# Flat rows on GpSimd instead of ScalarE, and two steps of the turn put elsewhere, in a fused GNN, attention and mixture-of-experts kernel

## The chip, the core and the metric

One core of a Trainium2 chip runs the whole program. The metric is the device time of one execution in microseconds (us). The kernel before took 1414.81 us, the median of three runs from 1413.39 to 1417.18 us.

## What is computed

The input is 128 graphs of 128 tokens with 128 features, and one 128x128 adjacency matrix for each graph. Cut to what matters, the reference computes:

```python
x1 = x + gnn(layernorm(x), adj)              # aggregate, 128->512, rms norm, silu, 512->128
y = layernorm(x1)
h = rmsnorm(y)                               # attention: 4 heads, 2 key/value heads, RoPE, causal
x2 = y + attention(h) @ wo.T
flat = rmsnorm(x2)                           # "flat" rows feed the router and the experts
weights = normalised top 2 of softmax(flat @ router_w.T)       # 8 experts
out = sum over e of weights[e] * (silu(flat @ w1[e].T) * (flat @ w3[e].T)) @ w2[e].T
result = x1 + x2 + out
```

## The kernel before, in words

There are two halves. The first half goes over 32 groups of four graphs (512 tokens, the 128 tokens of a graph on the partitions). It is a software pipeline written out by hand: every engine has one list of steps, `pipelined(engine, [(stage, step), ...])`, and each pass through the lists is called a turn. In turn i the stages work on different groups: Z on group i+1 (load, layernorm statistics, adjacency), A on group i (the GNN), B on group i-1 (queries, keys, values, scores), C on group i-2 (softmax, attention, x2, routing choice), D on group i-3 (the rows for the experts' lists). Turns 4 to 30 are a hardware loop on each engine, the others are written out. Within an engine the steps run in the order of its list; between engines only semaphores order them.

At the end of the first half each token's flat row is scattered to the list of its first and of its second expert in a tensor `sorted` in HBM, by GpSimd's indirect DMAs (L465, 8 in a turn). The second half takes the lists in 272 tiles of 128 rows, runs the expert's three matrices, and adds the results to the output by indirect DMAs (L483).

The steps around the change, by engine:

- VectorE's turn begins with `probsT_out_1` (C, L844): copies of the transposed probabilities of heads 0 and 1 out of PSUM. Then come `norm_2` (B, L796, four instructions that make `hn`; it waits for `rstd2_done` from GpSimd's L420), `sums_inverse` (L853), `gram_product` (L720), `stats_1` (L708, L714), `slots` (D, L920, a cast), `gates` (D, L886 to L896), `ms_out` (L726), `yT_out` (L859), `ropes_k` (B, L804, then two additions at L810 that write `kT`, each with both inputs in SBUF), `ropes_q` (L817), `x2_out` (C, L784 to L789), then `scale_hid_0` (L735) and the rest of the turn.
- GpSimd's turn: `tokens_step` (D, L414: waits until the eight scatters of the last turn have landed, adds 512 to the token numbers in `rows`, and signals `rows_free`), `sums_out` (D, L389, x1 += x2, 128x512), `rstd_1` (Z, L394 to L400), `rrms_1` (A, L405), `add_epsilon` (Z, L384, 128x512, adds epsilon's diagonal to the adjacency and signals `adj_ready`), `ratio_2` (B, L427 to L432), `ln_logits_out` (B, L438; it waits for VectorE's logits at L789), `scatter` (D, L465, eight indirect DMAs), `rstd_2` (A, L420; it waits for VectorE's variance at L774), `rrms_2` (C, L445 to L454).
- ScalarE's turn has `numerators` (D, L609), `flat_out` (D, L603: four activations of 128x128 that scale `x2` by `rrms2` into `rows`), `rsumT_out` (L589), `ln2_out` (L582), `norm_1` (Z, L516; it waits for `rstd1_done` from L400), `v_out` (L546), `rrms_out` (L523), the silus (L528) and `x2_squares` (L596).
- TensorE's `hn_turn` (L1124) waits for `hn_done` and for head 0's copy (`pT_done` at 2c+1); `attend` (L1181) waits for both copies (2c+2); after them come L1191, `mean_square` (L1077), `keys` (L1129), L1134, L1141, L1066, `spread` (L1087, waits for `v_done`) and `hidden_1` (L1098).
- SyncE's queue in a turn: the loads of the next group (L305, L307), which wait for `adj_ready`, and the store of the sums (L313), which waits for `xs_done` of L389.

Of the kernel before, what the change touches and what calls it, by code (L numbers as in the profile page):

```python
# [8 lines left out]
ALU = mybir.AluOpType  # L9
ACT = mybir.ActivationFunctionType  # L10
X_AXIS = mybir.AxisListType.X

BATCHES, TOKENS, DIM = 128, 128, 128
PER_GROUP = 4
# [49 lines left out]
def gnn_attention_moe(nc, t):  # L64
    ctx = ExitStack()
    with ctx:
        def sb(name, shape, dt=F32):
            return ctx.enter_context(nc.sbuf_tensor(name, shape, dt))
# [4 lines left out]
        def sem(name):  # L73
            return ctx.enter_context(nc.semaphore(name))


        def packed(name):

            sizes = [int(np.prod(shape)) for _, shape in PACKS[name]]
            tile = sb(f"{name}_pack", [128, sum(sizes)])  # L80
            views, at = [], 0
            for (_, shape), size in zip(PACKS[name], sizes):
                view = tile[:, at:at + size]
                views.append(view.rearrange("p (a b) -> p a b", a=shape[0]) if len(shape) == 2 else view)
                at += size
            return tile, views
# [79 lines left out]
        x2 = sb("x2", [128, PER_GROUP, DIM])  # L166
# [3 lines left out]
        rrms2 = sb("rrms2", [128, PER_GROUP])  # L170
        rows = sb("rows", [128, PER_GROUP, ROW])
# [49 lines left out]
        def S(name):  # L221

            if name not in sems:
                sems[name] = sem(name)
            return sems[name]
# [15 lines left out]
        def pipelined(eng, steps, last_steps=None, once=None):  # L241

            lag = {"Z": 1, "A": 0, "B": -1, "C": -2, "D": -3}

            def turn(i, fixed, steps=steps):
                for stages, step in steps:
                    groups = {s: i + lag[s.upper()] for s in stages}  # L250
                    if fixed:
                        groups = {s: g if 0 <= g < GROUPS else None for s, g in groups.items()}
                    missing = [s for s, g in groups.items() if g is None]
                    if len(missing) < len(groups) and not any(s.isupper() for s in missing):
                        step(*groups.values())
            for i in range(-1, 4):
                if once and i in once:
                    once[i]()
                turn(i, True)
            with eng.Fori(4, GROUPS - 1) as i:  # L260
                turn(i, False)
            turn(GROUPS - 1, True)
            for i in range(GROUPS, GROUPS + 3):
                turn(i, True, last_steps or steps)
# [17 lines left out]
        def since(n, first):  # L282

            return not isinstance(n, int) or n >= first

        def x1_of(g, lo=0, hi=COLS):
            return xs[:, bass.ds(g, 1), lo:hi].rearrange("p g n -> p (g n)")
# [76 lines left out]
        def _(pool):  # L364
# [16 lines left out]
            def add_epsilon(z):  # L381
# [2 lines left out]
                pool.tensor_tensor(adj_eps[:], adj_in[:], eps_ident[:].unsqueeze(1).to_broadcast([128, PER_GROUP, 128]),  # L384
                                   ALU.add).then_inc(S("adj_ready"), 1)

            def sums_out(d):
                pool.wait_ge(S("x2_done"), d + 1)
                pool.tensor_tensor(x1_of(d), x1_of(d), x2[:].rearrange("p b c -> p (b c)"), ALU.add  # L389
                                   ).then_inc(S("xs_done"), 1)  # L390
# [67 lines left out]
            def scatter(d):  # L458
# [4 lines left out]
                for k in range(CHOICES):  # L463
                    for n in range(PER_GROUP):
                        pool.indirect_dma_start(t["sorted"][:],  # L465
                                                bass.IndirectOffsetOnAxis(ap=slot[:, n, k:k + 1], axis=0),
                                                rows[:, n, :], None).then_inc(scattered[n][k], 16)

            pipelined(pool, [("D", tokens_step), ("D", sums_out), ("Z", rstd_1), ("A", rrms_1),
                             ("Z", add_epsilon), ("B", ratio_2), ("B", ln_logits_out), ("D", scatter), ("A", rstd_2),  # L470
                             ("C", rrms_2)],

                      [("D", tokens_step), ("D", sums_out), ("B", ratio_2), ("B", ln_logits_out), ("D", scatter), ("C", rrms_2)],
                      once={0: gnn_weights})


# [18 lines left out]
        def _(act):  # L495
# [100 lines left out]
                    act.activation(x2_sq[:], x2[:, n, :], ACT.Square, accum_out=ss2[:, n:n + 1]  # L596
                                   ).then_inc(S("ss2_done"), 1)

            def flat_out(d):
                act.wait_ge(S("rrms2_done"), d + 1)  # L600
                act.wait_ge(S("rows_free"), d)
                for n in range(PER_GROUP):
                    last = act.activation(rows[:, n, 0:DIM], x2[:, n, :], ACT.Copy, scale=rrms2[:, n:n + 1])  # L603
                last.then_inc(S("flat_done"), 1)

            def numerators(d):
                act.wait_ge(S("exponents_done"), d + 1)
                act.wait_ge(S("gates_done"), d)
                act.activation(numer8[:], exponents[:], ACT.Exp).then_inc(S("numer_done"), 1)  # L609

            pipelined(act, [("C", exps_1), ("A", agg_out), ("C", exps_2), ("C", probsT_out), ("C", rsum_widen), ("B", hnT_out),
                            ("D", numerators), ("D", flat_out), ("C", rsumT_out), ("C", ln2_out), ("Z", norm_1), ("B", v_out), ("A", rrms_out),
                            ("A", silus_1), ("C", x2_squares), ("A", silus_2)], once={1: other_weights})


# [35 lines left out]
        def _(dve):  # L651
# [188 lines left out]
            def probsT_out(c, heads):  # L840
                for h in heads:
                    dve.wait_ge(S("pT_psum"), 4 * c + h + 1)
                    dve.wait_ge(S("y_psum"), c)
                    dve.tensor_copy(probsT[:, h, :], pb[1 + h][:]).then_inc(S("pT_done"), 1)  # L844

            def probsT_out_1(c):
                probsT_out(c, range(2))

            def sums_inverse(c):

# [65 lines left out]
            def slots(d):  # L916
# [2 lines left out]
                dve.wait_ge(S("rows_free"), d)  # L919
                dve.tensor_copy(slot[:], slot_f[:]).then_inc(S("slot_done"), 1)  # L920

            pipelined(dve, [("C", probsT_out_1), ("B", norm_2), ("C", sums_inverse), ("A", gram_product),
                            ("Z", stats_1), ("D", slots), ("D", gates), ("A", ms_out), ("C", yT_out), ("B", ropes_k),
                            ("B", ropes_q), ("C", x2_out), ("A", scale_hid_0), ("B", q_sum), ("A", scale_hid_1), ("C", choose),
                            ("A", scale_hid_2), ("C", ranked), ("B", maxes_1), ("A", x1_first), ("B", maxes_2),
# [47 lines left out]
            for n in range(2):  # L973
                of_table = table_diag[:, n, :].rearrange("p (k n) -> p k n", k=CHOICES)
                for c in range(TABLE_COLS):
                    lo, hi = 128 * c, min(128 * c + 128, TILES_PER_CHOICE)
                    last = dve.tensor_tensor(of_table[:, :, lo:hi],
                                             ident[:, 0:hi - lo].unsqueeze(1).to_broadcast([128, CHOICES, hi - lo]),
                                             table_cols[:, n, :, c:c + 1].to_broadcast([128, CHOICES, hi - lo]), ALU.mult)
# [399 lines left out]
```

## Time and profile before

| what | value |
|---|---|
| median of three runs | 1414.81 us |
| the profiled execution's own time | 1414.34 us |
| its span in the profile | 1412.5 us |
| first half (groups) | up to about 810 us of the span |
| second half (expert tiles) | from about 810 us to the end |
| busy over the span: TensorE, ScalarE, GpSimd, VectorE | 93%, 78%, 72%, 68% |

The profile page gives busy times of each engine and the costliest groups of instructions; the trace behind it gives every instruction with its start. In the timeline view, neighbouring instructions of one line are merged: "x2" after the shapes says that two are in the row, and the second number is then the time from the first one's start to the last one's end. The bracket at the end is the idle time of the engine before the instruction, with what ended it.

### The profile page before, as it was taken

How to read it: one execution, taken by the hardware profiler on the slowest of the kernel's cores; microseconds unless marked ns; L12 is line 12 of the kernel's file. 1: busy time of each engine (PE TensorE's matmuls, PEld its weight loads, DVE VectorE, ACT ScalarE, POOL GpSimd, SP SyncE). 2: the span in 40 equal slices, each digit the busy share in tenths (PEclk: the TensorE clock that was granted, in tenths of full speed). 3: DMA queues.
4: the chain of work that ended last, by engine and by line, in shares of the span. 5: the costliest groups of instructions: out<-in, count | busy, mean ns of one | idle time of the engine just before them, and what ended most of it. 6: DMA issues, size and time to landing. Idle time of an engine off the chain costs nothing.

```text
span 1412.5 us, 43941 instructions
## 1 busy us (share of the span) xinstructions
PE 1319.0 (93%) x11338; PEld 1097.6 (78%) x11339; DVE 957.2 (68%) x3184; ACT 1100.2 (78%) x2961; POOL 1022.0 (72%) x1148
## 2 busy tenths in 40 slices
PE   6999999999999999999998399999999999999996
PEld 4676666666666666666665299999999999999996
DVE  4889898989898989898988434444444444444443
ACT  2698989898988898989897477777777777777774
POOL 2367777777777777777776757777777677777776
PEclk9999999999999999999999599999999999999999
DMA  2711111111111111111111244444444444444443
GB/s 102 240 54 62 51 62 51 62 51 62 51 62 51 61 51 61 52 61 52 60 38 38 71 62 63 61 63 61 64 60 62 74 64 61 63 61 62 63 62 39
DMA packets 124754, 90.11 MB, mean 64 GB/s; under 512 B 17328, under 2 KB 111664, under 8 KB 124464
## 3 DMA queue, kind: packets, MB, share of 16 engines
q0 software_dynamic: 47360, 35.16, 17.6%
q1 hardware_dynamic: 76496, 53.36, 12.7%
q10 hardware_dynamic: 864, 1.19, 0.2%
q8 instruction: 14, 0.23, 0.1%
q14 instruction: 20, 0.16, 0.0%
HBM read 41.88 MB, written 47.78 MB: 63 GB/s over the span
## 4 chain that ended last, share of the span: by engine, by line
PE 55%; DVE 18%; issue 13%; ACT 7%; POOL 4%; DVEq 2%; DMA 1%; ACTq 0%; POOLq 0%; SPq 0%
PE pb L1240 13%; PE pb L1245 12%; PE pb L1253 6%; PE pa L1253 6%; PE pa L1113 5%; DVE hid L735 3%; ACT x_sq L596 3%; DVE rope_q L817 3%; ACT hid L528 2%; PE pb L1129 2%; PE pb L1181 2%; PE pa L1262 2%; PE pa L1077 2%; DVE xs L751 2%; POOL sorted L465 2%
## 5 line engine op out<-in xcount | busy, mean ns | idle before, releaser
L483 POOL DMA_INDIRECT out<-rope_q,token x272 | 423.2, 1556 | 169.8 <-issue 126.6
L628 ACT ACTIVATE hid<-w13e,attention_pack 128x768 f32 x272 | 254.3, 935 | 142.5 <-issue 133.3
L990 DVE TENSOR_TENSOR probsT<-pb,probsT 128x384 f32<-128x384 f32 x272 | 151.7, 558 | 285.5 <-ACT probsT L643 281.6
L465 POOL DMA_INDIRECT sorted<-rows,slot x256 | 252.6, 987 | 91.6 <-issue 88.4
L1240 PE MATMUL pb<-tokT,hid 128*128 128x128 f32 x1632 | 231.3, 278 | 1.2 <-ACT tokT L635 1.0
L1245 PE MATMUL pb<-tokT,hid 128*128 128x128 f32 x1632 | 227.6, 276 | 0.0
L1240 PEld LDWEIGHTS pb<-tokT,hid 128*128 128x128 f32 x1632 | 205.1, 193 | 6.3 <-issue 2.2
L1245 PEld LDWEIGHTS pb<-tokT,hid 128*128 128x128 f32 x1632 | 205.1, 193 | 0.0
L554 ACT ACTIVATE probs<-pb,neg_max 128x128 f32<-128x128 f32 x512 | 182.6, 405 | 3.6 <-DVE neg_max L831 3.2
L643 ACT ACTIVATE probsT<-pb 128x384 f32<-128x384 f32 x272 | 128.4, 472 | 2.5 <-PE pb L1240 2.5
L1113 PEld LDWEIGHTS pa<-gnn_pack,hid 128*128 128x128 f32 x1024 | 116.7, 192 | 12.1 <-ACT hid L528 12.1
L1113 PE MATMUL pa<-gnn_pack,hid 128*128 128x128 f32 x1024 | 122.8, 278 | 3.2 <-ACT hid L528 0.9
L554 ACT ACTIVATION_READ_ACCUMULATOR probs<-pb,neg_max 128x1 f32 x512 | 125.0, 244 | 0.0
L1253 PE MATMUL pb<-w2e,probsT 128*128 x816 | 113.4, 275 | 0.6 <-DVE probsT L990 0.6
L1253 PE MATMUL pa<-w2e,probsT 128*128 x816 | 113.4, 275 | 0.1
L528 ACT ACTIVATE hid<-hid,gnn_pack 128x512 f32<-128x512 f32 x128 | 88.6, 714 | 25.1 <-DVE hid L735 22.9
L1253 PEld LDWEIGHTS pb<-w2e,probsT 128*128 128x128 f32 x816 | 101.8, 192 | 0.8 <-issue 0.8
L1253 PEld LDWEIGHTS pa<-w2e,probsT 128*128 128x128 f32 x816 | 101.8, 192 | 0.3 <-issue 0.3
L735 DVE SCALAR_TENSOR_TENSOR hid<-pa,early_pack,rrms_cols 128x512 f32<-128x512 f32 x128 | 92.9, 745 | 8.4 <-PE pa L1098 5.7
L1162 PEld LDWEIGHTS pb<-early_pack,probs 128*128 128x128 f32 x512 | 57.0, 143 | 45.5 <-ACT probs L554 45.5
L635 ACT COPY tokT<-pa 128x128 f32<-128x128 f32 x272 | 72.4, 266 | 24.0 <-PE pa L1262 6.4
L1162 PE MATMUL pb<-early_pack,probs 128*128 128x128 f32 x512 | 77.5, 285 | 11.5 <-ACT probs L554 11.2
(200 smaller groups left out, 2706.6 us busy)
## 6 DMA issues: line engine op xcount, KB each, us to landing
probs<-sorted SPq DMA_DIRECT2D x272, 66.0 KB, 1.9
xs<-in_x SPq DMA_DIRECT2D x32, 256.0 KB, 2.6
adj_in<-in_adj SPq DMA_DIRECT2D x32, 256.0 KB, 2.8
out<-xs SPq DMA_DIRECT2D x32, 256.0 KB
out<-rope_q,token POOLq DMA_INDIRECT x272, 3.3
sorted<-rows,slot POOLq DMA_INDIRECT x256, 2.3
w13e<-in_w13e SPq DMA_DIRECT2D x1, 3072.0 KB, 13.7
out<-zero_rows SPq DMA_DIRECT2D x1, 2048.0 KB
```

The source lines that it names most:

```text
L465: pool.indirect_dma_start(t["sorted"][:], bass.IndirectOffsetOnAxis(ap=slot[:, n, k:k + 1], axis=0), rows[:, n, :], None).then_inc(scatter ...
L483: pool.indirect_dma_start(t["out"][:], bass.IndirectOffsetOnAxis(ap=token[:, u:u + 1], axis=0), expert_out[:, u, :], None, compute_op=ALU. ...
L554: last = act.activation(probs[:, h, n * 128:(n + 1) * 128], pb[1 + h][:, n * 128:(n + 1) * 128], ACT.Exp, bias=neg_max[:, h, n:n + 1], acc ...
L628: act.activation(w13[:, u % 2, :], w13e[:, bass.ds(expert, 1), :].rearrange("p e n -> p (e n)"), ACT.Copy, scale=norm2[:, 0:1]).then_inc(S ...
L643: act.activation(act_g[:, u % 2, :], pb[u % 2][:, 0:HID_WIDE], ACT.Silu).then_inc(S("g_done"), 1)
L735: dve.scalar_tensor_tensor(hid[:, c, :], pa[c % 2][:], b1g[:, c:c + 1], rrms_cols[:], ALU.add, ALU.mult).then_inc(S("scaled_done"), 1)
L990: dve.tensor_tensor(hhT[:, u % 2, :], pb[2 + u % 2][:, 0:HID_WIDE], act_g[:, u % 2, :], ALU.mult).then_inc(S("hh_done"), 1)
L1113: last = pe.matmul(pa[n // 2][:, cols(n % 2)], hid[:, c, cols(n)], w2g[:, c, :], start=False, stop=(n % 2 == 1 and c == GNN_CHUNKS - 1))
L1162: last = pe.transpose(pb[1 + h][:, cols(n)], probs[:, h, cols(n)], ident[:])
L1240: last = pe.matmul(pb[u % 2][:, cols(c)], w13[:, u % 2, cols(c)], tokT[:, u % 2, :], start=True, stop=True)
L1245: last = pe.matmul(pb[2 + u % 2][:, cols(c)], w13[:, u % 2, cols(HID_CHUNKS + c)], tokT[:, u % 2, :], start=True, stop=True)
L1253: last = pe.matmul((pb[4], pa[2])[u % 2][:, 0:DIM], hhT[:, u % 2, cols(c)], w2e[:, bass.ds(e, 1), c, :].rearrange("p e n -> p (e n)"), sta ...
```

## The change

The step `flat_out` is taken from ScalarE's list and written as one GpSimd instruction of 128x512, with `rrms2` broadcast along the features; GpSimd does it in front of `sums_out`. On GpSimd `ratio_2` is put in front of `add_epsilon`. On VectorE head 1's copy leaves the front of the turn and stands behind `sums_inverse`.

```diff
+            def flat_out(d):                                        # gpsimd
+                pool.wait_ge(S("rrms2_done"), d + 1)
+                if since(d, 1):
+                    pool.wait_ge(S("rows_free"), d)
+                pool.tensor_tensor(rows[:, :, 0:DIM], x2[:], rrms2[:].unsqueeze(2).to_broadcast([128, PER_GROUP, DIM]),
+                                   ALU.mult).then_inc(S("flat_done"), 1)

-            pipelined(pool, [("D", tokens_step), ("D", sums_out), ("Z", rstd_1), ("A", rrms_1),
-                             ("Z", add_epsilon), ("B", ratio_2), ("B", ln_logits_out), ("D", scatter), ("A", rstd_2),
+            pipelined(pool, [("D", tokens_step), ("D", flat_out), ("D", sums_out), ("Z", rstd_1), ("A", rrms_1),
+                             ("B", ratio_2), ("Z", add_epsilon), ("B", ln_logits_out), ("D", scatter), ("A", rstd_2),
                              ("C", rrms_2)],
-                      [("D", tokens_step), ("D", sums_out), ("B", ratio_2), ...
+                      [("D", tokens_step), ("D", flat_out), ("D", sums_out), ("B", ratio_2), ...

-            def flat_out(d):                                        # scalar
-                act.wait_ge(S("rrms2_done"), d + 1)
-                act.wait_ge(S("rows_free"), d)
-                for n in range(PER_GROUP):
-                    last = act.activation(rows[:, n, 0:DIM], x2[:, n, :], ACT.Copy, scale=rrms2[:, n:n + 1])
-                last.then_inc(S("flat_done"), 1)
-                            ("D", numerators), ("D", flat_out), ("C", rsumT_out), ...
+                            ("D", numerators), ("C", rsumT_out), ...

+            def probsT_out_0(c):                                    # vector
+                probsT_out(c, range(1))
             def probsT_out_1(c):
-                probsT_out(c, range(2))
+                probsT_out(c, range(1, 2))
-            pipelined(dve, [("C", probsT_out_1), ("B", norm_2), ("C", sums_inverse), ("A", gram_product),
+            pipelined(dve, [("C", probsT_out_0), ("B", norm_2), ("C", sums_inverse), ("C", probsT_out_1), ("A", gram_product),
```

## Rows read from the trace of the kernel before

**Rows 1.** Windows: stretch, then busy us and count of each engine, TensorE's clock, DMA
```profile
100.00:738.00 638.00, 601.95 (x5198) 426.78 (x5196) 574.99 (x1949) 567.75 (x1818) 505.07 (x731) 1.00 0.17 56
...
860.00:1400.00 540.00, 538.88 (x4772) 534.26 (x4770) 243.22 (x753) 394.63 (x753) 390.52 (x251) 1.00 0.46 62
```

**Rows 2.** Waits of VectorE, ScalarE, GpSimd, 100 to 780 us: total, times, longest
```profile
DVE xs L751 <- PE pa L1113: 15.4, 28, 0.6
...
ACT rrms_cols L523 <- PE pb L1087: 28.4, 28, 1.0
...
POOL minus_mean L397 <- POOL var L394: 4.3, 27, 0.2
```

**Rows 3.** Timeline of VectorE, one turn from 408.25, and the turn's start before it
```profile
384.69 1.29 DVE L844 COPY probsT<-pb 128x512 f32<-128x512 f32 x2 [0.35 <-issue]
...
408.25 1.29 DVE L844 COPY probsT<-pb 128x512 f32<-128x512 f32 x2 [0.35 <-issue]
409.45 1.11 DVE L796 TENSOR_SCALAR hn<-xs,mv,rstd 128x128 f32 x4
...
412.56 0.30 DVE L920 CAST slot<-slot_f 128x8 int32<-128x8 f32 x1
412.77 0.17 DVE L886 TENSOR_REDUCE gate_sums<-numer 128x4 f32<-128x32 f32 x1
...
415.46 2.37 DVE L810 TENSOR_TENSOR kT<-rope_k 64x512 f32<-64x512 f32 x2
...
419.89 0.74 DVE L735 SCALAR_TENSOR_TENSOR hid<-pa,early_pack,rrms_cols 128x512 f32<-128x512 f32 x1
```

**Rows 4.** Timeline of GpSimd in the same turn
```profile
407.92 1.04 POOL L420 TENSOR_TENSOR rstd<-var,minus_half 128x4 f32<-128x4 f32 x1 [0.46 <-DVE var L774]
...
411.55 1.28 POOL L389 TENSOR_TENSOR xs<-xs,x 128x512 f32 x1
412.78 0.21 POOL L394 TENSOR_TENSOR var<-mv,ln_eps 128x4 f32<-128x4 f32 x1
...
415.52 1.76 POOL L384 TENSOR_TENSOR adj_eps<-adj_in,eps_ident 128x512 f32<-128x512 f32 x1
417.24 0.65 POOL L427 TENSOR_TENSOR var_rstd<-var,rstd 128x4 f32<-128x4 f32 x1
...
420.11 0.24 POOL L438 TENSOR_TENSOR ln_logits<-v,ratio 128x32 f32<-128x32 f32 x1 [0.67 <-DVE logits L789]
```

**Rows 5.** Timeline of VectorE and GpSimd in the next turn, where GpSimd came late
```profile
432.60 1.04 POOL L420 TENSOR_TENSOR rstd<-var,minus_half 128x4 f32<-128x4 f32 x1
433.88 1.11 DVE L796 TENSOR_SCALAR hn<-xs,mv,rstd 128x128 f32 x4 [0.79 <-POOL rstd L420]
436.14 1.28 POOL L389 TENSOR_TENSOR xs<-xs,x 128x512 f32 x1
436.99 0.46 DVE L920 CAST slot<-slot_f 128x8 int32<-128x8 f32 x1
437.36 0.17 DVE L886 TENSOR_REDUCE gate_sums<-numer 128x4 f32<-128x32 f32 x1
439.89 2.37 DVE L810 TENSOR_TENSOR kT<-rope_k 64x512 f32<-64x512 f32 x2
454.48 0.96 POOL L465 DMA_INDIRECT sorted<-rows,slot  x1 [0.30 <-issue]
```

**Rows 6.** Timeline of VectorE and GpSimd, last turns, which have no L384
```profile
745.74 1.39 DVE L810 TENSOR_TENSOR kT<-rope_k 64x512 f32<-64x512 f32 x2
784.68 1.27 POOL L389 TENSOR_TENSOR xs<-xs,x 128x512 f32<-128x512 f32 x1
784.83 1.14 DVE L920 CAST slot<-slot_f 128x8 int32<-128x8 f32 x1 [2.47 <-POOL rows L414]
```

**Rows 7.** Timeline of ScalarE in the turn from 408.25
```profile
411.99 1.27 ACT L603 ACTIVATE rows<-x,rrms 128x128 f32<-128x128 f32 x4
...
418.70 0.59 ACT L523 COPY rrms_cols<-pb 128x512 f32<-128x512 f32 x1 [1.01 <-PE pb L1087]
```

More of the change, by code:

```diff
@@ L467, in scatter @@
                                                 rows[:, n, :], None).then_inc(scattered[n][k], 16)
-            pipelined(pool, [("D", tokens_step), ("D", sums_out), ("Z", rstd_1), ("A", rrms_1),
-                             ("Z", add_epsilon), ("B", ratio_2), ("B", ln_logits_out), ("D", scatter), ("A", rstd_2),
+            pipelined(pool, [("D", tokens_step), ("D", flat_out), ("D", sums_out), ("Z", rstd_1), ("A", rrms_1),
+                             ("B", ratio_2), ("Z", add_epsilon), ("B", ln_logits_out), ("D", scatter), ("A", rstd_2),
                              ("C", rrms_2)],
-                      [("D", tokens_step), ("D", sums_out), ("B", ratio_2), ("B", ln_logits_out), ("D", scatter), ("C", rrms_2)],
+                      [("D", tokens_step), ("D", flat_out), ("D", sums_out), ("B", ratio_2), ("B", ln_logits_out), ("D", scatter), ("C", rrms_2)],
                       once={0: gnn_weights})
@@ L611, in _ @@
             pipelined(act, [("C", exps_1), ("A", agg_out), ("C", exps_2), ("C", probsT_out), ("C", rsum_widen), ("B", hnT_out),
-                            ("D", numerators), ("D", flat_out), ("C", rsumT_out), ("C", ln2_out), ("Z", norm_1), ("B", v_out), ("A", rrms_out),
+                            ("D", numerators), ("C", rsumT_out), ("C", ln2_out), ("Z", norm_1), ("B", v_out), ("A", rrms_out),
                             ("A", silus_1), ("C", x2_squares), ("A", silus_2)], once={1: other_weights})
```

## The prediction

> **What bounds the kernel now.** I read the windows first [rows 1]. From 860 us on TensorE is busy 538.88 of 540 us; the change touches nothing there. All of the question lies in the first half, where in 638 us VectorE is busy 575, ScalarE 568 and GpSimd 505. The turn is very regular: VectorE's turn starts at 384.69 and 408.25, a period of 23.56 us [rows 3], and 27 such turns lie between 102 and 738 us.
>
> The waits [rows 2] say who holds the turn. ScalarE waits 1.0 us in every turn at L523 (28.4 us in 28), GpSimd 0.46 at L420 and 0.67 at L438 [rows 4]; VectorE's longest regular wait is 0.55 us at L751 (15.4 us in 28), and that one ends with work that VectorE itself released earlier. So VectorE's own order is the loop, and the timeline [rows 3] shows it without a gap worth naming from 408.25 to past L735. ScalarE has slack behind the step that is removed, GpSimd a little.
>
> Inside VectorE's turn one thing is not work. The two additions at L810 take 2.37 us; where no L384 runs they take 1.39 [rows 3, 6]. GpSimd's L384 begins at 415.52, just behind the first addition: it takes 1.76 us where L389 with the same width takes 1.28, and the second addition starts only as it ends [rows 3, 4]. So they hold each other up: VectorE loses 2.37 - 1.39 = 0.98 us a turn. The same hold shows at the cast L920: 1.14 us in the drain, where it starts inside L389 (784.68 to 785.95) and ends with it [rows 6], 0.30 and 0.46 in ordinary turns [rows 3, 5].
>
> **Part 1, four activations off ScalarE.** 1.27 us a turn goes [rows 7]. It frees nothing on the path: what follows it (L589, L582, L516, L546) leads to L523, which waits 1.0 us for TensorE already [rows 2]. Gain taken: 0. If ScalarE were the bound it would be 1.27 a turn (rival D).
>
> **Part 2, `ratio_2` ahead of `add_epsilon`.** No instruction is added. L384 no longer meets L810: VectorE -0.98 us a turn. L384 itself gets back 1.76 - 1.28 = 0.48 and L427 some 0.45 (0.65 where L394, of the same size, takes 0.21) [rows 4]. `adj_ready` comes about 4 us later, so SyncE's two loads issue at about 421 and not 417; they land in under 3 us and are wanted in the next turn, so this costs nothing.
>
> **Part 3, head 1's copy behind `sums_inverse`.** Nothing is added, but what stood behind the copy moves up only until the next wait. `hn` needs L420: in the late turn L796 started 433.88 - 432.60 = 1.28 us after L420 did [rows 5]. So `hn` can start at 407.92 + 1.28 = 409.20, not at 409.45 [rows 3, 4]: 0.25 earlier, not the 0.64 of a copy, and GpSimd's L420 is now directly in VectorE's path. The copy then comes in behind: L720, the statistics and L920 are 0.62 - 0.25 = 0.37 later, L920 at 412.93. TensorE's keys come some 0.3 us earlier, but VectorE's queue is not ready for them. Gain by itself: at most the 0.15 us of pauses that part 4 counts.
>
> **Part 4, one GpSimd product.** The trace has none with this broadcast. L389, 128x512 with two inputs, takes 1.28 us [rows 4]; that is the nearest row and I take it. L384's 1.76 would be the upper end, but its excess is the hold of L810. The lower end: L394's four columns take 0.21 and L438's 32 take 0.24 [rows 4], a slope of some 1.4 ns a column (0.20 to 0.24 over 28), which for 512 columns gives about 0.93. GpSimd's queue then reads: where L389 began, at 411.55, the product first waits for L414's signal, 0.15 us by what L397 waits for L394 (4.3 us in 27, [rows 2]), and begins at 411.70; `sums_out` at 412.93 (L389 to L394 is 1.23, [rows 4]), ending at 414.21; everything behind is 1.38 later.
>
> Now two 512-wide instructions stand back to back on GpSimd where VectorE wants L920, due at 412.93. The second takes the place of the first: L920 ends 0.03 after the 512-wide instruction does, L886 starts 0.09 before that (437.42, 437.45, 437.36 in [rows 5]). So L886 starts at 414.21 + 0.03 - 0.09 = 414.15, not 412.77: **+1.38**. If L920 is first, the same hold falls on the gates behind it, L887, L890 and L896, whose two inputs both lie in SBUF like L810's. From L886 to L810 it is 2.53 us when no pause lies between (437.36 to 439.89, [rows 5]), 2.69 now: -0.15. L810 starts 1.23 later, at 416.69.
>
> The SBUF page of the Trainium skill (SBUF — State Buffer, Who interferes with whom) says the same of both: the port pair that VectorE shares with GpSimd is locked for a whole instruction, and a copy in a two-port mode or an instruction with two SBUF inputs that comes second waits. It also says that an instruction with at most one SBUF input outside those modes does not contend, which would speak against rival C below.
>
> The later steps: ScalarE's L516 waits for L400, 1.38 later, while the queue in front of it is 1.27 shorter; `v` and L523 come up to 0.4 later, an estimate from how far L400 then trails. L523, 418.70 to 419.29 now [rows 7], ends by 419.7, before L735 (419.89 plus the delay) [rows 3]. L427 and L428 now meet L810 and lose 0.45 and 0.55 on GpSimd; VectorE loses nothing by them.
>
> **The sum.** VectorE: +1.23 - 0.98 = +0.25 us a turn. GpSimd must fit too: in the late turn it needed 455.44 - 432.60 = 22.84 us from L420 to the end of the scatter [rows 5]. Take off the waits that vanish (0.67 at L438, some 0.35 at L384, 0.45 at L427), add 1.23 + 0.15 for the product and its wait and 1.0 at L427 and L428: 23.75, against 23.56. So GpSimd, which had a microsecond to spare, is full as well, and the two agree on +0.2 to +0.25. 27 turns: +6.75. The last four turns have no L384 to win from and pay the longer hold, about 1.15 each, on a chain that runs through L920, the gates and the scatter: +4.6. The first turns with L384 and no lists win about 1.0. Together +10.4 on the profiled execution's 1414.34 us (its span is 1412.5, the rest lies around it): 1424.7; the median of the runs is 0.5 above that execution: **1425**.
>
> **Rivals.** A, faster: the lists' cast gets in between the two wide instructions (412.93 against 412.93 is a tie) and the gates, of at most eight columns, are not held. For it: no row shows so small an instruction with two inputs beside a wide one. Against: L810 was held for its whole length. VectorE then gains 0.98 - 0.11 = 0.87; GpSimd, no longer meeting L810, needs 22.76. The turn is 0.80 shorter; 27 turns less 21.6, the head's 1.0 against the tail: 1393.
>
> B, no change: the product takes 0.93. Both loops lose 0.35 of the burden: -0.10 a turn, -2.7, tail +3.2, head -1.0: 1414.
>
> C, slower still: L384, now at about 419.65 to 420.9, meets L735 at 420.1, which has a column of constants and one tile in SBUF. If that counts as two inputs, L735 waits up to 0.65 more: 27 turns, +17, 1441. It decides as soon as a 0.74 us L735 is seen longer.
>
> D, ScalarE held the turn: 1.27 in 31 turns, 1375. The waits at L523 speak against it. That the change does nothing at all would need the product to be hidden and L384 to meet something as long as L810; that is B's time.
>
> **How the numbers follow.** Forecast 0.50, A 0.22, B 0.13, C 0.10, D 0.05. The forecast's own range is 1417 to 1433 (0 to 0.35 us a turn, tail 3 to 6 us, and the product's 1.28 up to 0.1 more). Both signs hold weight, so the full range goes down to A: 1392 to 1434; outside are C, D and the lower part of A. A measurement here tells 0.3%, about 4 us, from nothing. Faster: A and D, 0.27. Within: B and the forecast's lower edge, 0.18. Slower: 0.55.
>
> **What would show it.** Right: L810 back at 1.39, L920 or one of the gates at over 1 us in every turn, L420 without its 0.46 us wait, a period near 23.8, four L603 gone and ScalarE's waits at L589, L516 and L523 grown. Wrong: a period under 23.3; L920 and the gates short (A); a product under 1.1 us (B); an L735 over 1 us (C). The second half must be as long as before.

## The result: 0.4% faster, where slower was forecast

The changed kernel takes 1407.43 us, the median of four runs (1407.08 to 1409.3), against 1414.74 for the kernel before on the same chip: a ratio of 0.9956, with a 95% interval of 0.9944 to 0.9968, and 7.3 us less. The forecast was 1425. The profiled execution of the changed kernel was the slowest of its four, 1409.3 us with a span of 1407.5, so the two profiles are 5.0 us apart and not 7.3.

Its windows, with the columns of [rows 1], now from 100 to 730 us and in the second half:

```profile
100.00:730.00 630.00, 603.03 (x5190) 426.47 (x5188) 564.11 (x1948) 534.77 (x1706) 522.61 (x757) 1.00 0.17 56
852.00:1392.00 540.00, 538.81 (x4770) 534.16 (x4769) 243.21 (x753) 395.54 (x754) 390.50 (x252) 1.00 0.48 63
```

The second half is what it was. ScalarE lost its four activations a turn (1706 instructions in these 630 us, 1818 in the 638 us before), GpSimd took the work over. One turn of VectorE, to be held against [rows 3]:

```profile
403.68 0.69 DVE L844 COPY probsT<-pb 128x512 f32<-128x512 f32 x1 [0.34 <-issue]
404.62 1.11 DVE L796 TENSOR_SCALAR hn<-xs,mv,rstd 128x128 f32 x4 [0.26 <-POOL rstd L427]
...
408.36 0.94 DVE L923 CAST slot<-slot_f 128x8 int32<-128x8 f32 x1
409.21 0.17 DVE L889 TENSOR_REDUCE gate_sums<-numer 128x4 f32<-128x32 f32 x1
...
411.50 1.39 DVE L810 TENSOR_TENSOR kT<-rope_k 64x512 f32<-64x512 f32 x2
412.92 1.29 DVE L817 TENSOR_TENSOR rope_q<-pb,attention_pack 128x512 f32<-128x512 f32 x2
...
415.08 0.75 DVE L735 SCALAR_TENSOR_TENSOR hid<-pa,early_pack,rrms_cols 128x512 f32<-128x512 f32 x1
...
426.95 0.69 DVE L844 COPY probsT<-pb 128x512 f32<-128x512 f32 x1 [0.34 <-issue]
```

And GpSimd in the same turn, to be held against [rows 4]. Line numbers past 386 have grown by 7 on GpSimd and on ScalarE (up to L603), and by 3 on TensorE and on VectorE's lines past 843: L889 is the old L886, L923 the old L920, L1101 the old L1098:

```profile
403.35 1.04 POOL L427 TENSOR_TENSOR rstd<-var,minus_half 128x4 f32<-128x4 f32 x1 [0.42 <-DVE var L774]
...
407.01 1.04 POOL L391 TENSOR_TENSOR rows<-x,rrms 128x512 f32<-128x512 f32 x1
408.00 1.26 POOL L396 TENSOR_TENSOR xs<-xs,x 128x512 f32 x1
...
411.95 0.29 POOL L434 TENSOR_TENSOR var_rstd<-var,rstd 128x4 f32<-128x4 f32 x1
412.20 0.74 POOL L435 TENSOR_TENSOR minus_mean<-zeros,mv 128x4 f32<-128x4 f32 x1
...
414.28 1.27 POOL L384 TENSOR_TENSOR adj_eps<-adj_in,eps_ident 128x512 f32<-128x512 f32 x1
415.51 0.24 POOL L445 TENSOR_TENSOR ln_logits<-v,ratio 128x32 f32<-128x32 f32 x1
```

What these rows show: the turn is 23.27 us (403.68 to 426.95) and was 23.56. L810 is back at 1.39 us, because L384 now runs at 414.28, behind it. The price is at L923: it starts 0.36 us after the addition L396 did, which stands right behind the wide product, and ends with it (409.30 against 409.26). So the gates, the small instructions from L889 on, begin 5.53 us after the turn's start; it was 4.52 [rows 3].

The waits from 100 to 780 us (total, times, longest), of VectorE, ScalarE and GpSimd:

```profile
DVE hn L796 <- POOL rstd L427: 9.0, 29, 1.3
...
ACT rsumT L596 <- PE pa L1194: 32.7, 30, 2.3
ACT rrms_cols L530 <- PE pb L1090: 28.4, 28, 1.0
ACT ln L523 <- POOL shift L407: 17.2, 27, 0.7
...
POOL rstd L427 <- DVE var L774: 11.1, 27, 0.4
```

ScalarE spends what it was relieved of waiting, 1.1 us each time for TensorE at L596 (the old L589) and 0.6 for GpSimd at L523 (the old L516); at L530 (the old L523) it waits 1.0 us as before. GpSimd still waits 0.4 us a turn at L427: it is not full.

**Where the 5 us between the profiles are.** `hn` of the loop's first turn starts 1.0 us earlier (102.0 against 103.0). From there to the last `hn`, 28 turns on, it takes 652.1 us where it took 659.5: 7.4 less. The drain, from the last `hn` to the first adding DMA of the second half, takes 62.2 us (754.1 to 816.3) where it took 59.2 (762.4 to 821.6): 3.0 more. Together that is 5.3 less by the unrounded times. The second half then lasts as long as before, 582.4 us against 582.3, between the first and the last of these:

```profile
L490 POOL DMA_INDIRECT out<-rope_q,token x272: 1553/1557/1607, 816.3 to 1398.7; - x136
```

### The profile page after: what moved, and what is told of

Same layout as the page of the kernel before. It is cut to its first block, busy times and chain, and to the rows that moved or that the text cites. A ratio compares the mean times of both kernels' runs of the same rounds, so it can differ in the third digit from the quotient of the medians.

```text
span 1407.5 us, 43844 instructions
## 1 busy us (share of the span) xinstructions
PE 1320.0 (94%) x11338; PEld 1098.0 (78%) x11339; DVE 946.7 (67%) x3184; ACT 1062.4 (75%) x2833; POOL 1045.7 (74%) x1180
## 4 chain that ended last, share of the span: by engine, by line
PE 43%; POOL 36%; issue 14%; DVE 3%; POOLq 1%; ACT 1%; DMA 1%; SPq 1%; DVEq 0%; ACTq 0%
POOL sorted L472 15%; PE pb L1243 13%; PE pb L1248 12%; PE pb L1256 6%; PE pa L1256 6%; POOL xs L396 2%; POOL rstd L427 2%; POOL rstd L405 2%; POOL rrms L457 2%; PE pa L1265 2%; POOL rrms L412 2%; POOL ln_rstd L436 2%; POOL adj_eps L384 1%; POOL out L490 1%; PE pa L1116 1%
## 5 line engine op out<-in xcount | busy, mean ns | idle before, releaser
L472 POOL DMA_INDIRECT sorted<-rows,slot x256 | 257.0, 1004 | 81.4 <-issue 78.9
L535 ACT ACTIVATE hid<-hid,gnn_pack 128x512 f32<-128x512 f32 x128 | 88.6, 714 | 17.9 <-DVE hid L735 17.4
L735 DVE SCALAR_TENSOR_TENSOR hid<-pa,early_pack,rrms_cols 128x512 f32<-128x512 f32 x128 | 93.0, 746 | 11.3 <-PE pa L1101 6.1
```

The source lines that it names most:

```text
L472: pool.indirect_dma_start(t["sorted"][:], bass.IndirectOffsetOnAxis(ap=slot[:, n, k:k + 1], axis=0), rows[:, n, :], None).then_inc(scatter ...
L735: dve.scalar_tensor_tensor(hid[:, c, :], pa[c % 2][:], b1g[:, c:c + 1], rrms_cols[:], ALU.add, ALU.mult).then_inc(S("scaled_done"), 1)
```

## The experiments

Eleven kernels ran, each timed in five rounds against the kernel before. That one measured 1414.4 us beside runs 1 to 4, 1413.85 beside runs 5 to 8 and 1414.85 beside runs 9 to 11. The turn is worked out from the starts of L720 (L722 in run 10), which runs once a turn, 27 times in the loop: the mean turn is the last minus the first start over 26, the usual turn is the median of the 26. In every profile one turn at about 430 us is 0.4 to 1.1 us longer than the usual one, and run 10 has a second (24.45 and 24.84). Just ahead of it GpSimd's second scatter starts 1.1 to 2.0 us after the first has ended, and 0.3 us in other turns; why, no run shows. Turns that the text compares are the usual ones.

| kernel | us | ratio to before, interval | L720 in the loop, first and last | mean turn | usual turn |
|---|---|---|---|---|---|
| before | 1414.74 | | 104.2, 717.7 | 23.60 | 23.56 |
| the change | 1407.43 | 0.9956 [0.9944, 0.9968] | 103.7, 710.0 | 23.32 | 23.28 |
| 1: `ratio_2` alone | 1405.68 | 0.9941 [0.9929, 0.9953] | 104.0, 710.4 | 23.32 | 23.30 |
| 2: the copy alone | 1413.86 | 1.0 [0.9991, 1.0008] | 104.7, 717.7 | 23.58 | 23.53 |
| 3: the product alone | 1432.91 | 1.0134 [1.0118, 1.015] | 104.5, 734.6 | 24.23 | 24.19 |
| 4: `ratio_2` and the copy | 1405.08 | 0.9935 [0.9923, 0.9947] | 103.7, 709.6 | 23.30 | 23.28 |
| 5: product and `ratio_2` | 1408.28 | 0.9958 [0.9945, 0.9971] | 104.0, 710.7 | 23.34 | 23.30 |
| 6: run 1, query sum earlier | 1395.99 | 0.987 [0.9853, 0.9887] | 102.2, 700.8 | 23.03 | 23.00 |
| 7: the change, query sum earlier | 1416.25 | 1.0018 [1.001, 1.0027] | 102.5, 716.8 | 23.63 | 23.60 |
| 8: the change, sums later | 1410.95 | 0.9976 [0.9968, 0.9985] | 103.4, 710.9 | 23.37 | 23.33 |
| 9: run 6, logits' step earlier | 1399.8 | 0.9892 [0.9876, 0.9909] | 104.0, 704.0 | 23.08 | 23.05 |
| 10: the change, product in halves | 1411.82 | 0.9978 [0.9968, 0.9989] | 103.7, 712.9 | 23.43 | 23.33 |
| 11: run 7, logits' step earlier | 1422.08 | 1.0048 [1.0034, 1.0062] | 103.9, 721.1 | 23.74 | 23.71 |

**Runs 1 to 4** take the change apart.

Run 1, only the order of two steps on GpSimd:

```diff
-                             ("Z", add_epsilon), ("B", ratio_2), ("B", ln_logits_out), ...
+                             ("B", ratio_2), ("Z", add_epsilon), ("B", ln_logits_out), ...
```

> The kernel before with only ratio_2 put ahead of add_epsilon; flat rows stay on ScalarE. Theory T (VectorE's order paces the turn, and TensorE's L1098 caps what it can win, since L735 cannot start before about 11.3 us after VectorE's turn began, against 11.64 now): the two additions at L810 take 1.39 us, but the turn is only some 0.34 us shorter, about -10 us in all, 1405, and L735 now waits for TensorE. Rival V (VectorE alone paces it): -0.98 us a turn, about -27 us, 1388. Rival S (the whole change's gain came from ScalarE's relief): no change.

It gives 8.7 us, all of the change's gain and a little more. VectorE saves 0.98 us a turn at L810 (2.37 to 1.39) and the turn gets only 0.26 shorter. The rest goes in waits for TensorE: some 0.2 ahead of L784, which starts as L1066 ends, and most of it at L735, where VectorE did not wait before.

```profile
388.70 1.39 DVE L810 TENSOR_TENSOR kT<-rope_k 64x512 f32<-64x512 f32 x2
...
392.91 0.75 DVE L735 SCALAR_TENSOR_TENSOR hid<-pa,early_pack,rrms_cols 128x512 f32<-128x512 f32 x1 [0.49 <-PE pa L1098]
```

Run 2, only the place of head 1's copy:

```diff
-            pipelined(dve, [("C", probsT_out_1), ("B", norm_2), ("C", sums_inverse), ("A", gram_product),
+            pipelined(dve, [("C", probsT_out_0), ("B", norm_2), ("C", sums_inverse), ("C", probsT_out_1), ("A", gram_product),
```

> The kernel before with only head 1's copy put behind sums_inverse. Theory T: hn waits 0.26 us for L420, what stands behind is at most 0.37 us later, and the pauses in front of L726 and L804 (0.4 us together) take that up: 0 within 0.1 us a turn, 1412 to 1418. Rival C (this placement is where the gain lies, by earlier keys on TensorE): -0.3 us a turn, about -8 us.

Nothing, within 0.1%. `hn` starts a quarter of a microsecond earlier, now behind GpSimd's L420, and L810 keeps its 2.37 us.

Run 3, only the product: `flat_out` on GpSimd ahead of `sums_out`, with both placements as before.

```diff
-            pipelined(pool, [("D", tokens_step), ("D", sums_out), ...
+            pipelined(pool, [("D", tokens_step), ("D", flat_out), ("D", sums_out), ...
-                            ("D", numerators), ("D", flat_out), ("C", rsumT_out), ...
+                            ("D", numerators), ("C", rsumT_out), ...
```

> The kernel before with only the flat rows moved to GpSimd, in front of sums_out; add_epsilon stays ahead of ratio_2. Theory T: the lists' cast or the gates are held about 0.9 us, and L384, pushed 1.1 us, still meets L810, which comes later too: +0.6 us a turn, about +17 us, 1432. Rival S (ScalarE's relief is the gain): about -7 us. Rival P (the push alone takes L384 away from L810): about -8 us, like the whole change.

It costs 18.5 us. The timeline of VectorE and GpSimd in one turn shows the hold one place further on than in the changed kernel, at a gate of four columns, and the collision at L810 still there:

```profile
396.80 0.19 DVE L920 CAST slot<-slot_f 128x8 int32<-128x8 f32 x1
397.00 1.21 DVE L887 TENSOR_TENSOR gate_sums<-numer 128x4 f32<-128x4 f32 x1
400.29 2.40 DVE L810 TENSOR_TENSOR kT<-rope_k 64x512 f32<-64x512 f32 x2
395.93 1.04 POOL L391 TENSOR_TENSOR rows<-x,rrms 128x512 f32<-128x512 f32 x1
396.93 1.26 POOL L396 TENSOR_TENSOR xs<-xs,x 128x512 f32 x1
400.88 1.27 POOL L384 TENSOR_TENSOR adj_eps<-adj_in,eps_ident 128x512 f32<-128x512 f32 x1
```

The turn is 0.63 us longer (24.19 against 23.56): where VectorE has nothing to spare, the hold is paid.

Run 4, both placements, with the four activations left on ScalarE:

> The kernel before with both placements, flat rows stay on ScalarE. Theory T: like the first kernel of this call, -0.3 us a turn within 0.1, about -9 us, 1405; it beats the whole change by a little, or equals it, because the flat product on GpSimd gives nothing and holds VectorE. Rival S: no change. Rival V: about -27 us.

It is at 1405.08, and its turn at 23.28 like the changed kernel's. So beside `ratio_2` the product costs nothing in the turn, and what it costs in all, 2.3 us, lies in the drain (59.1 us here, from 753.7 to 812.8, and 62.2 in the changed kernel). By the profiles of all versions the drain takes 58.3 to 59.2 us without the product and 60.1 to 62.2 with it; the changed kernel's profile is at the upper end. The timeline says why the turn is no longer. This is run 4:

```profile
380.41 0.69 DVE L844 COPY probsT<-pb 128x512 f32<-128x512 f32 x1 [0.35 <-issue]
...
387.60 1.39 DVE L810 TENSOR_TENSOR kT<-rope_k 64x512 f32<-64x512 f32 x2
389.02 1.29 DVE L817 TENSOR_TENSOR rope_q<-pb,attention_pack 128x512 f32<-128x512 f32 x2
...
391.81 0.75 DVE L735 SCALAR_TENSOR_TENSOR hid<-pa,early_pack,rrms_cols 128x512 f32<-128x512 f32 x1 [0.49 <-PE pa L1101]
```

From the turn's start to L810 it is 7.19 us here and 7.82 in the changed kernel: the hold makes VectorE 0.63 late. To L735 it is 11.40 in both. Run 4 loses the 0.63 in pauses and in the wait for TensorE at L735, the changed kernel loses it at the cast, held by GpSimd's L396. Time that an engine would otherwise spend waiting is its slack.

**Runs 5 to 8.** Run 5 is the whole change with the copy back at the front of the turn:

> The whole change without the copy's new place. Theory T: the lists' cast or a gate is held about 1 us whatever the copy does, hn no longer waits for L427, and L735 starts where it does in the whole change: 0 within 0.1 us a turn against the whole change, 1405 to 1410. Rival C (the copy's place is part of the gain once the flat rows are on GpSimd): 0.25 us a turn slower, about 1414.

1408.28, within the interval of the change: the copy's place is worth nothing here either.

Run 6 is run 1, with the query sum (L824) moved ahead of the first L735, into the wait for TensorE:

```diff
-                            ("B", ropes_q), ("C", x2_out), ("A", scale_hid_0), ("B", q_sum), ("A", scale_hid_1), ("C", choose),
+                            ("B", ropes_q), ("C", x2_out), ("B", q_sum), ("A", scale_hid_0), ("A", scale_hid_1), ("C", choose),
```

> The kernel before with ratio_2 ahead of add_epsilon, and on VectorE q_sum ahead of scale_hid_0, so that the 0.49 us in which L735 waits for TensorE's L1098 is filled by the addition of the queries. Theory T (TensorE's L1098 took back two thirds of the 0.98 us): up to 0.45 us a turn less than with ratio_2 alone, 1393 to 1396. Rival (the wait at L735 is slack and ScalarE or TensorE's L1113 paces the turn behind it): no change from ratio_2 alone, 1405.

1395.99: 17.9 us faster than the kernel before beside it, and 11.4 faster than the change; of all versions it is the best. The wait at L735 is gone, though L824 runs beside L384 and takes 0.96 us for 0.68:

```profile
385.84 1.27 POOL L384 TENSOR_TENSOR adj_eps<-adj_in,eps_ident 128x512 f32<-128x512 f32 x1
386.70 0.96 DVE L824 TENSOR_TENSOR rope_q<-rope_q 128x512 f32<-128x512 f32 x1
```

Run 7 is the same move in the changed kernel:

> The whole change with q_sum ahead of scale_hid_0. Theory T: VectorE waits only 0.13 us for L1101 in the whole change, since its hold at L923 has eaten the rest of the slack, so there is at most 0.13 us a turn to win: 1403 to 1408. Rival (the order of q_sum is itself worth something): as much as in the kernel before this one of the call.

A miss, and the most useful of the runs: 1416.25, 20 us above run 6 and above the kernel before. The expectation saw that only 0.13 us of slack was left to fill, but not what the move costs: L824 now runs beside L384 and takes 1.15 us for 0.68. The turn is 0.32 longer than the changed kernel's, which is about this 0.47 less the 0.13. Against run 6 the hold at the cast is paid as well: L810 is 7.82 us from the turn's start (7.21 in run 6) and L735 12.35 (11.74 in run 6), and the turns differ by 0.60 (23.60 and 23.00). Of these 0.61 at L810 a pause that run 6 has ahead of L784 takes up 0.19, and L824 adds as much again, 1.15 against 0.96:

```profile
393.54 1.27 POOL L384 TENSOR_TENSOR adj_eps<-adj_in,eps_ident 128x512 f32<-128x512 f32 x1
394.20 1.15 DVE L824 TENSOR_TENSOR rope_q<-rope_q 128x512 f32<-128x512 f32 x1
```

Run 8 takes the two wide instructions apart, in the changed kernel:

```diff
-            pipelined(pool, [("D", tokens_step), ("D", flat_out), ("D", sums_out), ("Z", rstd_1), ("A", rrms_1),
+            pipelined(pool, [("D", tokens_step), ("D", flat_out), ("Z", rstd_1), ("D", sums_out), ("A", rrms_1),
```

> The whole change with sums_out put between rstd_1 and rrms_1 on GpSimd, so that two wide instructions no longer stand back to back. Theory T: L923 falls from 0.94 to about 0.3 us and no gate is held; L735 then waits for TensorE as with the placements alone: 1404 to 1407. Rival G (GpSimd's fuller queue, not the hold, is what the product costs): 1407 to 1409, with L427 and hn waiting as in the whole change.

A miss of another kind. The cast is free (0.14 us), as expected, but the wide addition now stands where VectorE does `kT`:

```profile
387.29 1.27 POOL L396 TENSOR_TENSOR xs<-xs,x 128x512 f32 x1
387.89 1.91 DVE L810 TENSOR_TENSOR kT<-rope_k 64x512 f32<-64x512 f32 x2
```

The hold was moved from the cast to L810, and the turn is 0.05 longer, not shorter. But this hold is not what is paid, for L735 still waits for TensorE behind it:

```profile
392.11 0.75 DVE L735 SCALAR_TENSOR_TENSOR hid<-pa,early_pack,rrms_cols 128x512 f32<-128x512 f32 x1 [0.15 <-PE pa L1101]
```

What changed is GpSimd's queue: it now waits 0.46 us at L401 for VectorE's statistics, its wait at L427 falls from 0.42 to 0.06, and `hn` comes 0.04 later (0.99 us after the turn's start, 0.94 in the changed kernel). That is rival G's mechanism, though the time lies above its range.

**Runs 9 to 11.** Run 9 is run 6 with `ln_logits_out` ahead of `add_epsilon`, so that L384 comes after the query sum; run 11 is the same edit in run 7:

```diff
-                             ("B", ratio_2), ("Z", add_epsilon), ("B", ln_logits_out), ("D", scatter), ...
+                             ("B", ratio_2), ("B", ln_logits_out), ("Z", add_epsilon), ("D", scatter), ...
```

> Ratio_2 and the query sum in their new places as in the run before, and ln_logits now ahead of add_epsilon on GpSimd, so that L384 should come after the query sum. T (VectorE sets the turn there, and each hold of it counts in full): L824 back from 0.96 to 0.68 us, 0.28 a turn, about 7.5 us, 1388 to 1390. Rival U (GpSimd, whose scatter comes later by a wait for the logits, then sets it): its idle time of 0.67 us ahead of rstd_2 vanishes and hn comes later, 1394 to 1399.

> The whole change, the query sum ahead of scale_hid_0, and ln_logits ahead of add_epsilon. In the run without the last edit (1416.25) L824 took 1.15 us for 0.68 beside L384. T1 (that hold is what kept the query sum's new place from paying): L824 at 0.68, 0.47 a turn less, about 1403 to 1405. T2 (the hold at the cast and gates now counts in full, and L824 is only part): the turn gets 0.2 to 0.5 shorter, 1403 to 1411, and stays 10 us or more above the run without the product (1396). U (GpSimd is full and its later scatter sets the turn): 1414 or more.

In both the query sum is back at 0.68 us, and in both it does not pay: 1399.8 and 1422.08, as the rival U said (run 9 comes out just above the end of its range). GpSimd now waits for the logits with L384 behind that wait, here in run 11, and its next turn starts late; VectorE waits for it at `hn`:

```profile
386.57 1.11 DVE L796 TENSOR_SCALAR hn<-xs,mv,rstd 128x128 f32 x4 [0.78 <-POOL rstd L427]
...
397.11 0.56 POOL L445 TENSOR_TENSOR ln_logits<-v,ratio 128x32 f32<-128x32 f32 x1 [0.83 <-DVE logits L789]
```

So run 7's loss at L824 could not be had back in this way. That run 7 stands 20.3 us above run 6 (19.0 by their profiles) is the longer turn and the drain: 27 turns of 0.60 are 16.2 us, and the drain takes 60.8 us (761.1 to 821.9) against 58.5 (744.6 to 803.1).

Run 10 is the change with a dearer product, in two instructions of 128x256:

```diff
-                pool.tensor_tensor(rows[:, :, 0:DIM], x2[:], rrms2[:].unsqueeze(2).to_broadcast([128, PER_GROUP, DIM]),
-                                   ALU.mult).then_inc(S("flat_done"), 1)
+                for n in range(0, PER_GROUP, 2):
+                    last = pool.tensor_tensor(rows[:, n:n + 2, 0:DIM], x2[:, n:n + 2, :],
+                                              rrms2[:, n:n + 2].unsqueeze(2).to_broadcast([128, 2, DIM]), ALU.mult)
+                last.then_inc(S("flat_done"), 1)
```

> The whole change with the wide product in two halves, two instructions of 128x256: some 0.2 us longer in all (1.24 against 1.04), close to the price that the forecast took. T (the hold ahead of the gates has by now used up the slack ahead of L735, which is down to about 0.1 us): sums_out 0.2 later, gates and L735 0.1 to 0.2 later, 27 turns and a drain of four: +3 to +6 us on the change, 1410 to 1414. Rival (slack is left, the price of the product does not matter): 1407. The forecast's own reckoning for a product of 1.28 was 1425.

```profile
384.28 1.18 POOL L392 TENSOR_TENSOR rows<-x,rrms 128x256 f32<-128x256 f32 x2
385.63 1.09 DVE L925 CAST slot<-slot_f 128x8 int32<-128x8 f32 x1
```

The halves take 1.18 and not the 1.24 expected, 0.14 more than the one product, the cast is held for as much more (1.09), and L810 and L784 start 0.14 later. L735 does not: it is at 11.41 us from the turn's start (380.95), where the changed kernel had 11.40. From L784 to L735 it took 0.96 us there and takes 0.82 here, so the changed kernel still had some 0.13 us of slack, and the dearer product just uses it up. What does come later is TensorE's second L1098 (here L1103), which waits for the logits: 0.29 us, and 0.15 in the changed kernel.

```profile
391.54 0.55 DVE L786 TENSOR_TENSOR x<-pa,ln 128x384 f32<-128x384 f32 x1
392.36 0.74 DVE L737 SCALAR_TENSOR_TENSOR hid<-pa,early_pack,rrms_cols 128x512 f32<-128x512 f32 x1
392.50 1.13 PE L1103 MATMUL pa<-agg,gnn_pack 128*128 128x512 f32 x2 [0.29 <-DVE logits L791]
```

The usual turn is 0.05 longer, a third of the product's 0.14. The time is 4.4 us above the change, in the expected range; 27 turns of 0.05 are 1.4 of it. The profiled execution is only 0.9 above the change's, with 1.5 in its second long turn and a drain 2.1 shorter, so where the other 3 us lie is not shown.

## Why the prediction was wrong

**The step that failed is the size of the hold in Part 4.** Its mechanism was right: two wide GpSimd instructions stand back to back, VectorE's cast falls inside the second, and the gates wait. The forecast put VectorE 1.23 us late at L810. It was 0.61 (7.82 from the turn's start; it was 7.21 [rows 3]). Against a gain of 0.98 that turns the sign. The 0.62 come from three terms:

- the product: taken at 1.28, the duration of L389; measured 1.04, 0.24 less. The lower end of 0.93 was closer.
- the product's start: 3.45 us into the turn forecast, 3.33 measured, 0.12 less, most of it at L457 in front of it, which took 1.11 us as L450 in the turn read for the forecast and takes 1.01 here.
- the pauses between the gates and L810: 0.15 forecast from the late turn [rows 5], 0.40 measured (2.69 to 2.29). The forecast took that late turn as one without pauses; it still had 0.07 ahead of L726 and 0.16 ahead of L804, which both read what TensorE writes. Where VectorE comes a whole microsecond late, all it needs is there.

With the measured hold the forecast's own sum is 0.61 - 0.98 = -0.37 a turn on VectorE.

**What the sum left out** is TensorE's bound ahead of L735. The forecast looked for other bounds at ScalarE's L523, which it found out of the way, and at GpSimd, which it found full; that VectorE would wait for L1098 was not among its steps. The kernel before shows it already, in the turn of [rows 3]:

```profile
411.27 1.08 PE L1181 MATMUL pb<-probsT,v 128*32 128x128 f32 x32
418.50 1.02 PE L1098 MATMUL pa<-agg,gnn_pack 128*128 128x512 f32 x2
```

The first L1098 ends at 419.52, 11.27 us into the turn, and L735 started at 11.64. Where VectorE waits for it (runs 1, 4 and 8), L735 starts at 11.40 to 11.45. So with TensorE's order as it is, L735 could come some 0.2 us earlier and no more. Of the 0.98, run 1 gets 0.26 and loses the rest waiting. This works in both directions: it takes most of the gain, and it makes the hold of 0.63 us free (run 4 against the change) with 0.13 to spare (run 10). Run 3 and run 7 show the hold's price where there is no such slack: 0.63 and 0.60 a turn.

How much of the miss each made: on the profiled execution the forecast was 1424.7 and the measured time 1409.3, 15.4 less. The turns make 14.1 of it (forecast 6.75 more, measured 7.4 less) and the drain 1.6. In a single turn the miss is 0.53 (forecast +0.25, measured -0.28): the hold makes -0.62, TensorE's bound +0.13. The other 2.2 us of the 17.6 lie between single executions: the profiled one is 1.9 above the median of its four, where the forecast put it 0.3 below.

Point by point:

- L810 back at 1.39 us, and L384 at 1.27 for 1.76: as forecast. It is the whole gain, and run 1 has it alone.
- The signs named beforehand: the period is not near 23.8 us but, at 23.28, just under the 23.3 that was to show the forecast wrong; the product is under 1.1 us, as in B; GpSimd keeps 0.42 of its 0.46 us wait at the old L420. ScalarE's waits at the old L589 and L516 grew; at the old L523 it stayed 1.0 us.
- L920 held in every turn: as forecast, but for 0.94 us in the loop and not for over 1. Rival A needed gates that are not held; run 3 (L887 at 1.21) and the drain below refute that. A tie between cast and addition, as the forecast had it, did not come: the product's shorter price put the addition 0.36 ahead.
- `hn` 0.95 us behind the first copy: 0.94. Worth nothing by itself: run 2.
- The four activations worth 0: right. Run 4, with them on ScalarE, is no slower than the change, and rival D's 39 us are nowhere.
- GpSimd full at 23.75 us a turn: wrong. It waits 0.42 in 23.28, so it needs 22.86. Beside the product's 0.24, the two small instructions behind `rrms_1` lose less to L810 (0.29 and 0.74 where they take 0.20 and 0.19 alone, a loss of 0.64 where the forecast had 1.0), and the gap ahead of the scatter shrinks from 0.62 to 0.28. Runs 9 and 11, which give GpSimd a wait of 0.8 to 1.0 us, do make it the bound.
- The head 1.0 us shorter: 1.0. The drain 4.6 longer: 3.0. A last turn, VectorE and GpSimd:

```profile
777.76 0.17 DVE L923 CAST slot<-slot_f 128x8 int32<-128x8 f32 x1 [2.32 <-POOL rows L421]
777.94 0.93 DVE L890 TENSOR_TENSOR gate_sums<-numer 128x4 f32<-128x4 f32 x1
778.90 1.19 DVE L893 SCALAR_TENSOR_TENSOR gate_sums<-gate_sums 128x4 f32<-128x4 f32 x1
777.80 1.04 POOL L391 TENSOR_TENSOR rows<-x,rrms 128x512 f32<-128x512 f32 x1
778.80 1.26 POOL L396 TENSOR_TENSOR xs<-xs,x 128x512 f32<-128x512 f32 x1
```

  Here the cast slips in ahead, and two gates are held, one under each wide instruction: 0.78 and 1.03 us over their usual 0.15 and 0.16, where before the cast lost 0.97 (1.14 for 0.17, [rows 6]). That is 0.84 a turn in the last two turns. In the two before them the gates wait for ScalarE, the first gate is held less, and it is 0.3 and 0.5: together some 2.5 of the 3.0.
- Rival C, L735 held by L384: the first L735 runs from 415.08 inside L384 (414.28 to 415.55) and takes 0.75 us, as ever. Refuted, in the way that the Trainium skill has it (SBUF — State Buffer, Who interferes with whom): outside the two-port modes an instruction with at most one input in SBUF does not contend. The trace agrees with 0.75 us, if L735's tile counts as an input there and its column of constants does not. The same section of the Trainium skill says that with two inputs in SBUF the one that comes second waits. The trace agrees, with L824 in runs 6 and 7 (0.96 and 1.15 us for 0.68) and a gate of four columns (1.21 for 0.15 in run 3). The cast L923 is held with one input, 0.94 us; by that section of the Trainium skill a cast is among the operations that can enter a two-port mode.
- Rival B, no change by a product of 0.93: its reckoning of the burden was the nearest to what the product did, but its result, no change, is not what happened, for it had neither the pauses nor TensorE's bound.

One thing is shown only in part: what sets the start of L1098 on TensorE. In all versions it starts 7.23 us after `attend` (L1181), with TensorE's instructions close behind one another in between. `attend` itself starts 3.00 to 3.05 us into the usual turn (only in runs 9 and 11, where `hn` is late, 3.28 and 3.54). With the copy behind `hn`, `hn` is 0.26 earlier, but `attend` waits for that copy too, which now ends at 2.76; so run 4, which has the copy there, has L735 where run 1 has it (11.40 and 11.42). That the 7.23 is TensorE's own work is read from the trace; no run has shortened it.

## What to carry to other kernels

A gain and a cost on the same queue are not simply added: find the next instruction on that queue that another engine releases, and read from the trace before how early it could be released at all. Slack ahead of it caps the gain and hides the cost, and it is used up once. Price an instruction held by another engine from the moment it is due to the end of the holder, and let the pauses behind it shrink to nothing. When an edit has several parts, time each alone and together: here one part was the whole gain, one was nothing, and one cost 18.5 us alone and some 2 beside the first.

## What the runs showed of the hardware

- A two-input product on GpSimd with one operand broadcast along the last axis takes 1.04 us for 128x512 in all 32 executions, as the group of the line shows (shortest, median and longest in ns); the additions of two full tiles of that size take 1.26 to 1.27. In two halves it takes 1.18. The Trainium skill (GPSIMD Engine Reference, Elementwise — side-by-side cycle accounting) puts such an operation of two inputs at about 2.6 cycles an element, and with its 1.2 GHz an estimate for 512 columns is 1.11 us before dispatch. The additions stand above that, the broadcast product below it; for the product the measurement decides. Whether the broadcast or the multiplication makes it cheaper was not tried apart.

```profile
L391 POOL TENSOR_TENSOR rows<-x,rrms x32: 1038/1040/1042, 80.6 to 793.6; 128x512 f32<-128x512 f32 x32
```

- The length of a hold is what is left of the instruction that holds, whatever the size of the held one: a gate of four columns, 0.15 us by itself, took 0.93 to 1.21 us beside a 512-wide GpSimd instruction, and ended within 0.03 us of it in run 3 (398.21 and 398.19).
